# A two-layer attention, expert and LUT network: stages joined, layer norm's scaling moved behind the projection, and the order of VectorE's work changed

## The chip, the cores and the metric

One Trainium2 chip; the program runs on its 8 cores at once. Every core has TensorE (PE), VectorE (DVE), ScalarE (ACT), GpSimd (POOL) and SyncE (SP, which here only issues DMAs). The metric is the time of one execution on the device, in microseconds of the slowest core.

## The reference

The input x is (4, 512, 256). Two layers follow one another, each of the form `x = x + attention(xn) * silu(ffn(xn))` with `xn = layernorm(x)`, that is `(x - mean) / sqrt(var + eps)`.

- Layer 0 attends causally over 512 positions with 16 heads. Queries come from a latent of 128, keys and values from a latent of 64, and both have 64 rotated lanes. Its FFN is a mixture of 7 routed experts, of which each position takes the top 2 of `gate + gate_bias` with a softmax over the two unbiased logits, and one shared expert: `silu(u @ Wgate + bgate) * u @ Wdown + bdown`, with `u = x @ Wup + bup`.
- Layer 1 attends causally with 16 heads again, with a query latent of 192 and a key latent of 64, both RMS-normed: `c_q = rmsnorm(x @ w_q_down.T)`, `c_kv = rmsnorm(kv[:64])`. The 64 rotated lanes of the keys, `kv[64:]`, aren't normed and are common to all heads. Its FFN has 688 inner columns, and its three weights are `lut[index]`, with a table of 16 entries: `silu(x @ gate) * (x @ up) @ down`.

All arithmetic is fp32.

## The kernel before, in words

Each pair of cores shares a batch. In layer 0 each core computes all 512 positions; in layer 1 it computes keys for 512 and queries for its own two tiles of 128 (256 positions, picked by a mask called `swap`). Activations lie transposed, as [128, 2, 512]: 256 features in two slices (m or c, 0 and 1) over 128 partitions, with the positions in the row. A product in fp32 is three matmuls of fp32r halves (`matmul3`, L78 to L80): high by high, low by high, high by low. So every operand is first split: ACT copies the high half, DVE (or POOL) subtracts to get the low one.

The program is a row of stages. Each stage (`Stage`, L109 to L112) is one block with a hand-written program for each engine, and semaphores tie them. Leaving a block is a barrier of all engines. The stages are

1. heads of layer 0 (`heads`, layer 0), with the opening, 27 to 169 us,
2. the experts (`experts`), 170 to 269,
3. the stage between the layers (`between`, names that begin with `be_`), 270 to 305,
4. heads of layer 1 (`heads`, layer 1), 306 to 397,
5. the last FFN and the output (`finish`), 398 to 421.

**A head's round on DVE** (L1020 to L1079). A head h belongs to pair p = h // 2, and e = h % 2. For each tile of queries PE makes scores, DVE takes their negated maximum (`hd_negmax`, L1020), ACT takes the exponential (L938), and PE transposes it (L873). DVE issues the maxima of all tiles but the last, then `invert` or `normalise` of the head before, then (e = 1) the folds' subtractions (L394 to L400), then (e = 0) `turns` of the next pair, which rotates keys and queries (L1005 to L1014, with additions on POOL at L1107 in layer 0), then the last tile's maximum.

**The router** (`Router`, layer 0 only) finds the two experts of a position with 14 tiny DVE instructions for `vector_pick` (L664 to L671, twice), 7 for `vector_logits` (L676 to L680), and 8 for `vector_probs` (L686 to L693); its tiles are called `hd_route`. In the kernel before they stand at the ends of heads 0, 1, 2 and 5, behind the last tile's maximum and so ahead of the next head's first three maxima.

**The decoding of the LUT weights** is spread over all stages. There are 16 chunks of 288 columns. For a chunk, DVE prepares bit masks (`lut_prepare`, L278, L279, then four of L285), POOL makes 8 leaves (L294; in layer 1 POOL makes 4 and ACT the other 4, L303), and DVE selects among them by predicated copies (`lut_select`, L318): the first level in two pieces of 2x288, then levels 2 and 3. ACT and POOL split the result (L329, L337). The padding of 688 columns to 768 carries a fifth bit value, and one more predicated copy (L322) zeroes it in the last chunk. One chunk is decoded in the opening, 5 in the heads of layer 0, 3 in the experts, 1 in the stage between, and 6 in the heads of layer 1. In layer 1 the first piece of the first level stands at the head of `turns`, the second behind the last tile's maximum.

**The experts.** For each expert PE does `up`, `gate` and `down` (L78 to L80, 512 columns each), and ACT and DVE the split of what comes out (`moe_UH`, `moe_UL`, `moe_GH`, `moe_GL`). POOL splits the weights (L1212). At the end ACT takes silu of the sum (L1333), DVE multiplies it by the attention and adds x (L1392, L1395), each for halves of 256 positions.

**The stage between.** PE sums x over the features for the mean (L426), DVE centres (L438), ACT squares (L454), PE sums for the variance (L432), ACT takes logarithm and exponential for the inverse root (L460, L464), DVE multiplies (L445), ACT and DVE split (L468, L449), and PE projects keys (`be_k_ps`) and own queries. Then come the RMS norms. Beside them the attention's weights for layer 1 are folded in 8 pairs (`Folds`: PE L374 and L379, ACT L385 to L389, DVE L394 to L400); those past the fourth are loaded by SP when the buffer of an earlier one is free.

## Time and profile before

| what | value |
|---|---|
| runs | 423.82, 424.85, 426.55 us; median 424.85 |
| the profiled execution | 424.79 us |
| its span, from the first to the last instruction (core 5, the slowest) | 423.0 us |
| spans of the 8 cores | 418.8 to 423.0 us |
| busy share of the span: PE, DVE, ACT, POOL | 80%, 70%, 53%, 42% |
| mean granted TensorE clock, core 5 | 0.931 |

A timeline row gives the start in us, the duration in us (from the first start to the last end, where xN stands for N instructions in a row), the engine, the line of the kernel, the operation, and out<-in with shapes; in square brackets stands how long the engine was idle ahead of it, and what released it. "PEq" is PE's instruction queue. A window row gives the stretch, its length, the busy time and count of PE, PEld, DVE, ACT and POOL, the granted TensorE clock (1.00 is 2.4 GHz, 0.50 is 1.2 GHz), the DMA share and GB/s.

### The profile page before, as it was taken

To read this page: it belongs to the slowest core of one execution; us is meant where nothing else is said; L and a number is where in the kernel's file an instruction comes from. 1 tells how busy PE (TensorE), PEld (TensorE's weight loads), DVE (VectorE), ACT (ScalarE), POOL (GpSimd) and SP (SyncE) were. 2 spreads that over 40 slices of the span, in tenths; PEclk is the share of its full clock that TensorE was granted. 3 is DMA by queue.
4 is the path that set the end of the run, shared out by engine and by line. 5 is a ranking of instruction groups with operands and counts; after the bars stand their busy time and mean duration, and the time that the engine had idled before them with its cause. 6 is when DMAs were issued, how large, how long until landed. Compare 5 with 4: busy or idle time off the path is not lost. (4 is left out here: it accounts for less than half of the span.)

```text
span 423.0 us, 5950 instructions; the slowest of 8 cores (418.8 to 423.0 us)
## 1 busy us (share of the span) xinstructions
PE 338.7 (80%) x1772; PEld 240.2 (57%) x1772; DVE 298.2 (70%) x639; ACT 224.3 (53%) x570; POOL 176.5 (42%) x202
## 2 busy tenths in 40 slices
PE   5776959989889777999996978597778866667795
PEld 3553636556566443777774746465556544444595
DVE  2778885998888882029989888599546787777231
ACT  2733545665855654346272725344627666776430
POOL 1085234568778831429595941313002222324100
PEclk9989799999899979899999998778969999998899
DMA  7521003304331110414628150045000101000000
GB/s 198 142 64 44 19 2 101 88 3 102 83 107 40 41 35 6 134 68 149 222 78 239 40 187 7 2 121 191 2 0 7 34 17 30 13 24 17 11 1 25
DMA packets 17128, 28.48 MB, mean 67 GB/s; under 512 B 3172, under 2 KB 9664, under 8 KB 16968
## 3 DMA queue, kind: packets, MB, share of 16 engines
q1 hardware_dynamic: 15080, 26.04, 20.7%
q10 hardware_dynamic: 2016, 2.07, 1.8%
q8 instruction: 14, 0.23, 0.2%
q14 instruction: 18, 0.15, 0.1%
HBM read 27.78 MB, written 0.32 MB: 66 GB/s over the span
## 5 line engine op out<-in xcount | busy, mean ns | idle before, releaser
L294 POOL TENSOR_SCALAR all_lut_leaf<-all_lut_bit,all_lut_steps,all_lut_table 128x288 f32<-128x288 int32 x104 | 65.3, 642 | 47.7 <-DVE all_lut_bits L285 47.0
L938 ACT ACTIVATE hd_probs<-hd_s_ps,hd_negmax 128x128 f32<-128x128 f32 (+2 forms) x96 | 51.7, 544 | 58.2 <-DVE hd_negmax L1020 57.7
L318 DVE COPY_PREDICATED all_lut_leaf<-all_lut_bits,all_lut_leaf 128x576 f32<-128x576 uint8 x64 | 59.2, 944 | 17.4 <-ACT all_lut_leaf L303 10.8
L873 PE MATMUL hd_t_ps<-all_identity,hd_probs 128*128 128x128 f32 x256 | 41.7, 288 | 12.9 <-ACT hd_probsT L947 12.6
L1020 DVE TENSOR_REDUCE hd_negmax<-hd_s_ps 128x1 f32<-128x128 f32 (+2 forms) x96 | 44.6, 500 | 8.7 <-PE hd_s_ps L854 5.9
L873 PEld LDWEIGHTS hd_t_ps<-all_identity,hd_probs 128*128 128x128 f32 x256 | 30.0, 147 | 28.2 <-issue 22.1
L337 POOL TENSOR_TENSOR all_lut_weights_lo<-all_lut_leaf,all_lut_weights_hi 128x288 fp32r<-128x288 f32 x16 | 13.3, 833 | 71.0 <-ACT all_lut_weights_hi L329 71.0
L947 ACT ACTIVATE hd_probsT<-hd_t_ps 128x128 f32<-128x128 f32 (+1 forms) x64 | 25.4, 432 | 22.3 <-PE hd_t_ps L873 22.3
L852 PE MATMUL hd_s_ps<-at0i_KE,hd_QE 128*128 128x128 f32 (+3 forms) x64 | 27.3, 541 | 6.1 <-ACT hd_probs L938 3.2
L1111 POOL TENSOR_TENSOR head_outputs<-head_outputs_unsplit,head_outputs 128x512 fp32r<-128x512 f32 (+1 forms) x14 | 15.0, 1072 | 23.0 <-ACT head_outputs L953 22.7
L852 PE MATMUL hd_s_ps<-at0i_KO,hd_QO 128*128 128x128 f32 (+3 forms) x64 | 22.1, 455 | 2.6 <-ACT hd_probs L938 2.6
L1342 DVE SCALAR_TENSOR_TENSOR moe_UL<-moe_up_ps,moe_b_up,moe_UH 128x512 fp32r<-128x512 f32 x16 | 11.2, 741 | 18.4 <-ACT moe_UH L1294 18.4
L852 PE MATMUL hd_s_ps<-at_KE,hd_QE 128*128 128x256 f32 (+1 forms) x32 | 14.1, 523 | 11.8 <-ACT hd_probs L938 9.6
L881 PE MATMUL hd_o_ps<-hd_probsT,at0i_V 128*64 128x512 f32 (+3 forms) x128 | 21.1, 477 | 1.4 <-ACT hd_probsT L947 1.4
L852 PE MATMUL hd_s_ps<-at_KO,hd_QO 128*128 128x256 f32 (+1 forms) x32 | 14.8, 548 | 9.1 <-ACT hd_probs L938 9.1
L1307 ACT ACTIVATE moe_GH<-moe_G 128x512 fp32r<-128x512 f32 x16 | 9.6, 634 | 21.3 <-DVE moe_G L1366 21.3
L1107 POOL TENSOR_TENSOR hd_QE<-all_gate,hd_RS 64x512 f32<-64x512 f32 x7 | 11.0, 1568 | 20.2 <-DVE hd_RS L1008 19.4
L938 ACT ACTIVATION_READ_ACCUMULATOR hd_probs<-hd_s_ps,hd_negmax 128x1 f32 x96 | 19.1, 199 | 0.0
L78 PE MATMUL moe_down_ps<-moe_GH,moe_hi_down 128*128 128x512 f32 x32 | 13.0, 406 | 6.8 <-DVE moe_GL L1371 6.8
L852 PEld LDWEIGHTS hd_s_ps<-at0i_KE,hd_QE 128*128 128x128 f32 x64 | 13.1, 243 | 9.2 <-issue 7.8
L881 PEld LDWEIGHTS hd_o_ps<-hd_probsT,at0i_V 128*64 128x64 f32 x128 | 9.1, 147 | 14.1 <-issue 11.1
L1212 POOL TENSOR_TENSOR moe_lo_up<-at_moe_raw_up,moe_hi_up 128x512 fp32r<-128x512 f32 x8 | 10.3, 1283 | 15.9 <-ACT moe_hi_up L1288 15.9
(315 smaller groups left out, 980.8 us busy)
## 6 DMA issues: line engine op xcount, KB each, us to landing
weights_to_fold<-in_fold SPq DMA_DIRECT2D x8, 640.0 KB, 4.8
at0i_stage_fold<-in_fold SPq DMA_DIRECT2D x8, 448.0 KB, 5.1
at_moe_raw_up<-in_w_up SPq DMA_DIRECT2D x8, 256.0 KB, 5.3
at_moe_raw_gate<-in_w_gate SPq DMA_DIRECT2D x8, 256.0 KB, 5.3
at_moe_raw_down<-in_w_down SPq DMA_DIRECT2D x8, 256.0 KB, 4.0
all_lut_index<-in_index ACTq DMA_DIRECT2D x14, 144.0 KB, 3.3
head_outputs_unsplit<-inv_sums SPq DMA_DIRECT2D x14, 128.0 KB, 4.0
at0i_stage_plain<-in_plain SPq DMA_DIRECT2D x8, 192.0 KB, 4.8
```

Source lines behind the costliest of these rows:

```text
L78: nc.tensor.matmul(out, w_hi, x_hi, start=first, stop=False)
L294: nc.gpsimd.tensor_scalar(g["leaf"][:, i, :], g["bit0"][:], g["steps"][:, i:i + 1], g["table"][:, 2 * i:2 * i + 1], ALU.mult, ALU.add).the ...
L318: nc.vector.copy_predicated(at[:, part, 0, :], mask, at[:, part, gap, :]).then_inc(lut.level_done, 1)
L337: nc.gpsimd.tensor_tensor(g["LL"][:, cols], g["leaf"][:, 0, :], plain(g["LH"][:, cols]), ALU.subtract).then_inc(lut.lo, 1)
L852: nc.tensor.matmul(out, q[:, p % 2, i * P:(i + 1) * P], kk[:, p % st.kbuf, 0:SEES[i] * P], start=True, stop=False)
L873: mm = nc.tensor.transpose(t_ps[i % 2][:, j * P:(j + 1) * P], PR[:, h % BACK, starts[i] + j, :], ident[:])
L881: mm = nc.tensor.matmul(o_ps[e * LAT:(e + 1) * LAT, FIRST[j] * P:NQ], st.V[:, j, :], PT[:, e, j, FIRST[j] * P:NQ], start=j == 0, stop=j == ...
L938: nc.scalar.activation(PR[:, h % BACK, starts[i]:starts[i + 1], :], score(h, i).rearrange("p (j n) -> p j n", j=SEES[i]), ACT.Exp, bias=NM ...
L947: nc.scalar.activation(PT[:, h % 2, 0:SEES[i], i * P:(i + 1) * P], t_ps[i % 2][:, 0:SEES[i] * P].rearrange("p (j n) -> p j n", j=SEES[i]), ...
L1020: nc.vector.tensor_reduce(NM[:, h % BACK, i:i + 1], score(h, i), AX.X, ALU.max, negate=True).then_inc(s.max_done, 1)
L1111: nc.gpsimd.tensor_tensor(st.outs.lo[:, p, :], scaled(p), plain(st.outs.hi[:, p, :]), ALU.subtract).then_inc(s.o_lo, 1)
L1342: ins = V.scalar_tensor_tensor(out=UL[:, e % 2, m, :], in0=ups[e % 2][:, m, :], scalar=b_up[:, e, m:m + 1], in1=plain(UH[:, e % 2, m, :]), ...
```

## The change

1. **LUT.** The weights are stored with 688 columns instead of 768 each, so 15 chunks do; no padding value, no zeroing copy, and `lut_prepare` has 5 instructions instead of 6. The stage between the layers decodes no chunk. Layer 1 still has one chunk in each of its pairs 1 to 6.
2. **Select.** The first level is one predicated copy over 4x288 in the experts and in layer 1. In layer 1 it stands behind the last tile's maximum alone, not ahead of the turns. In layer 0 it stays in two pieces.
3. **Router.** Its work is cut in smaller parts, which stand behind `invert`, with all four (or three) earlier maxima issued: the highest value in heads 1 and 3, the pick in 2 and 4, logits in 5, probabilities in 8.
4. **Experts and the stage between are one block.** `between` no longer opens a stage; it returns the closing part of each engine's program, and it uses the experts' PSUM banks (`moe_up_ps`, `moe_gate_ps`, `moe_down_ps`) and memory laid over what is dead by then. There is no barrier between. PE folds pair 0 ahead of the last `down`, and pair 1 behind it. The last `down` runs slice by slice of the output, so that silu, product and sum go per slice m. The centred input is split and projected directly; the inverse root is multiplied in on the way out of PSUM: keys by `be_rstd`, own queries by `be_own_rstd`. POOL scales the rotation tables by it, multiplies and splits the own normed input for the last FFN, and casts the own mask. The logarithm and exponential of the RMS norms are taken for keys and for queries apart. Folds may use a spare PSUM bank for pairs 1, 3, 5 and 7 (before 1, 5, 7).
5. **Finish.** The last of the six tiles of the FFN has 48 rows.

```diff
-SELECTS = ((1, slice(0, 2)), (1, slice(2, 4)), (2, slice(0, 2)), (3, slice(0, 1)))
+FIRST_WHOLE, FIRST_LEFT, FIRST_RIGHT = (1, slice(0, 4)), (1, slice(0, 2)), (1, slice(2, 4))
-LUT_START, LUT_HEADS0, LUT_EXPERTS, LUT_BETWEEN, LUT_HEADS1 = 0, range(1, 6), range(6, 9), 9, range(10, 16)
+LUT_START, LUT_HEADS0, LUT_EXPERTS, LUT_HEADS1 = 0, range(1, 6), range(6, 9), range(9, 15)
...
-                if layer == 1 and p - 2 in chunk_of:
-                    lut_select(nc, dve, g, lut, chunk_of[p - 2], FIRST_HALF)
                 for i, kind in enumerate(KINDS_ROPED):
                     if kind == "key" and p - 2 in chunk_of:
-                        lut_select(nc, dve, g, lut, chunk_of[p - 2], FIRST_LEVEL)
+                        lut_select(nc, dve, g, lut, chunk_of[p - 2], FIRST_PIECES)
...
                     (normalise if h - 1 >= HEADS - 2 else invert)(h - 1)
+                if layer == 0:
+                    if h in (1, 3):
+                        router.vector_highest(nc, dve, h // 2)
+                    if h in (2, 4):
+                        router.vector_pick(nc, dve, h // 2 - 1)
+                    if h == 5:
+                        router.vector_logits(nc, dve)
+                    if h == 8:
+                        router.vector_probs(nc, dve)
...
                 maxes(h, TILES - 1)
-                if layer == 0:
-                    if h < 2:
-                        router.vector_pick(nc, dve, h)
-                    if h == 2:
-                        router.vector_logits(nc, dve)
-                    if h == 5:
-                        router.vector_probs(nc, dve)
...
+                if e == EXPERTS - 1:
+
+                    pe.wait_ge(s.glu_lo, DC * (e + 1))
+                    for m in range(DC):
+                        for c in range(DC):
+                            mm = weigh(down_ps, "down", e, m, c, GH[:, e % 2], GL[:, e % 2], False, c == DC - 1)
+                        mm.then_inc(s.down_ready, 1)
+                    return
...
+                if e == EXPERTS + 1:
+                    closing.tensor_first(pe)
                 if e >= 2:
                     down(e - 2)
+            closing.tensor(pe)
...
+        norm.scalar_square(nc, act, 0)
+        norm.scalar_centred_high(nc, act, 0)
+        norm.scalar_square(nc, act, 1)
+        norm.scalar_centred_high(nc, act, 1)
+        norm.scalar_rstd(nc, act)
...
+        dve.wait_ge(norm.sem.rstd_ready, HALVES)
+        dve.wait_ge(s.k_ready, HALVES)
+        nc.vector.tensor_tensor(CK[:], k_ps[0][:], norm.rstd[:], ALU.mult).then_inc(s.raw_k, 1)
...
+    def gpsimd(pool):
+        pool.wait_ge(norm.sem.rstd_ready, HALVES)
+        for table in (st.sin, st.cos):
+            nc.gpsimd.tensor_tensor(table[:], table[:], norm.rstd[:], ALU.mult).then_inc(s.tables_scaled, 1)
```

VectorE, head 0 of layer 0 and the start of head 1, before:

```order
L1020 TENSOR_REDUCE hd_negmax<-hd_s_ps 128x1
L664 MEMSET hd_route 128x32
L665 TENSOR_TENSOR hd_route<-at_moe_logits,at_moe_b_select 128x4x7
L666 TENSOR_REDUCE hd_route_row<-hd_route 128x4
L667 TENSOR_TENSOR hd_route<-hd_route,hd_route_row 128x32
L668 TENSOR_TENSOR hd_route<-hd_route,at_moe_lane 128x32
L669 TENSOR_REDUCE hd_route_row<-hd_route 128x4
L670 TENSOR_TENSOR hd_route<-hd_route,hd_route_row 128x32
L671 SCALAR_TENSOR_TENSOR hd_route<-hd_route 128x32
L1020 TENSOR_REDUCE hd_negmax<-hd_s_ps 128x1 x3
L1027 RECIPROCAL hd_inv_sums<-hd_sums 128x4
```

VectorE, the same place after:

```order
L1046 TENSOR_REDUCE hd_negmax<-hd_s_ps 128x1 x4
L1053 RECIPROCAL hd_inv_sums<-hd_sums 128x4
L686 MEMSET hd_route 128x32
L687 TENSOR_TENSOR hd_route<-at_moe_logits,at_moe_b_select 128x4x7
L688 TENSOR_REDUCE hd_route_row<-hd_route 128x4
L689 TENSOR_TENSOR hd_route<-hd_route,hd_route_row 128x32
```

The last maximum of head 0 and the first three of head 1 now stand in a row, and four of the router's eight instructions follow them, ahead of head 1's folds; the other four stand in head 2.

VectorE in layer 1, from the prepared masks of one pair to the select of the chunk (`hd_RS` and `all_gate` are the turned queries' parts, `hd_QE` and `hd_QO` the even and odd heads' queries), before:

```order
L1020 TENSOR_REDUCE hd_negmax<-hd_s_ps 128x1 x2
L1027 RECIPROCAL hd_inv_sums<-hd_sums 128x2
L318 COPY_PREDICATED all_lut_leaf<-all_lut_bits,all_lut_leaf 128x2x288
L1005 TENSOR_TENSOR hd_RS<-hd_pj_ps,loaded_ahead 128x256
L1006 TENSOR_TENSOR all_gate<-hd_pj_ps,loaded_ahead 128x256
L1008 STREAM_SHUFFLE hd_RS<-hd_RS 128x256
L1014 TENSOR_TENSOR hd_QE<-all_gate,hd_RS 64x256
L1014 TENSOR_TENSOR hd_QO<-all_gate,hd_RS 64x256
L1020 TENSOR_REDUCE hd_negmax<-hd_s_ps 128x1
L318 COPY_PREDICATED all_lut_leaf<-all_lut_bits,all_lut_leaf 128x2x288
L1020 TENSOR_REDUCE hd_negmax<-hd_s_ps 128x1
```

VectorE, the same place after:

```order
L1046 TENSOR_REDUCE hd_negmax<-hd_s_ps 128x1 x2
L1053 RECIPROCAL hd_inv_sums<-hd_sums 128x2
L1031 TENSOR_TENSOR hd_RS<-hd_pj_ps,loaded_ahead 128x256
L1032 TENSOR_TENSOR all_gate<-hd_pj_ps,loaded_ahead 128x256
L1034 STREAM_SHUFFLE hd_RS<-hd_RS 128x256
L1040 TENSOR_TENSOR hd_QE<-all_gate,hd_RS 64x256
L1040 TENSOR_TENSOR hd_QO<-all_gate,hd_RS 64x256
L1046 TENSOR_REDUCE hd_negmax<-hd_s_ps 128x1
L342 COPY_PREDICATED all_lut_leaf<-all_lut_bits,all_lut_leaf 128x4x288
L1046 TENSOR_REDUCE hd_negmax<-hd_s_ps 128x1
```

The first piece of the select has left its place ahead of the turns, and the whole level now follows the last maximum of the even head.

VectorE from the last product of the experts to the second centring (`moe_GL` is the low half of the last product), before:

```order
L1371 TENSOR_TENSOR moe_GL<-moe_G,moe_GH 128x512 x2
L1392 TENSOR_TENSOR all_gate<-all_gate,beside_folds 128x2x256 x2
L1395 TENSOR_TENSOR all_x<-all_gate,all_x 128x2x256 x2
L109 UNCONDITIONAL_BRANCH
L1521 UNCONDITIONAL_BRANCH
L1524 MEMSET be_ln_eps 128x1
L1525 MEMSET be_eps 128x1
L278 CAST all_lut_bits<-all_lut_index 128x288
L279 TENSOR_SCALAR all_lut_bit<-all_lut_index 128x288
L285 TENSOR_SCALAR all_lut_bits<-all_lut_bits 128x72 x4
L438 SCALAR_TENSOR_TENSOR all_gate<-be_mean_ps,all_x 128x2x256 x2
```

VectorE, the same place after:

```order
L1418 TENSOR_TENSOR moe_GL<-moe_G,moe_GH 128x512 x2
L1583 MEMSET be_ln_eps 128x1
L1584 MEMSET be_eps 128x1
L1586 TENSOR_SCALAR be_qnorm<-loaded_ahead 128x2
L1589 TENSOR_TENSOR be_WL<-loaded_ahead,be_WH 128x512 x2
L1440 TENSOR_TENSOR all_gate<-all_gate,beside_folds 128x512
L1442 TENSOR_TENSOR all_x<-all_gate,all_x 128x512
L1440 TENSOR_TENSOR all_gate<-all_gate,beside_folds 128x512
L1442 TENSOR_TENSOR all_x<-all_gate,all_x 128x512
L456 SCALAR_TENSOR_TENSOR all_gate<-moe_gate_ps,all_x 128x2x256 x2
L467 TENSOR_TENSOR all_normed_lo<-all_gate,all_normed_hi 128x2x256 x2
```

The projection weights are split ahead of the product and sum, the branches out of the one block and into the other are gone from here, with the preparation of a chunk, and the low half of the centred input follows the centring at once.

## Rows read from the trace of the kernel before

**Rows 1.** Windows of the span: busy time of each engine, granted clock.

```profile
186.00:266.00 80.00, 69.79 (x281) 52.47 (x279) 70.25 (x94) 40.91 (x72) 51.05 (x47) 0.98 0.38 122
266.00:306.00 40.00, 29.66 (x158) 22.07 (x158) 30.75 (x69) 21.26 (x48) 8.65 (x11) 0.83 0.27 84
331.00:342.00 11.00, 7.99 (x56) 5.42 (x54) 8.39 (x24) 7.52 (x22) 3.47 (x6) 1.00 0.09 27
```

**Rows 2.** Timeline of DVE, heads 0 to 2 of layer 0.

```profile
37.01 0.09 DVE L664 MEMSET hd_route<- 128x32 f32 x1
...
40.63 1.09 DVE L1020 TENSOR_REDUCE hd_negmax<-hd_s_ps 128x1 f32<-128x128 f32 x3
...
44.73 0.17 DVE L666 TENSOR_REDUCE hd_route_row<-hd_route 128x4 f32<-128x32 f32 x1
...
46.06 1.09 DVE L1020 TENSOR_REDUCE hd_negmax<-hd_s_ps 128x1 f32<-128x128 f32 x3
...
54.95 0.90 DVE L676 TENSOR_TENSOR hd_route<-hd_route,at_moe_logits 128x32 f32<-128x32 f32 x1
...
57.79 1.07 DVE L1020 TENSOR_REDUCE hd_negmax<-hd_s_ps 128x1 f32<-128x128 f32 x3
```

**Rows 3.** Timeline of DVE in later heads of layer 0.

```profile
61.27 1.32 DVE L318 COPY_PREDICATED all_lut_leaf<-all_lut_bits,all_lut_leaf 128x576 f32<-128x576 uint8 x2
...
78.71 0.34 DVE L686 TENSOR_TENSOR hd_route_row<-hd_route_row 128x4 f32<-128x4 f32 x1
...
81.48 1.09 DVE L1020 TENSOR_REDUCE hd_negmax<-hd_s_ps 128x1 f32<-128x128 f32 x3
...
100.61 2.58 DVE L318 COPY_PREDICATED all_lut_leaf<-all_lut_bits,all_lut_leaf 128x576 f32<-128x576 uint8 x2 [1.19 <-POOL all_lut_leaf L294]
```

**Rows 4.** Timeline of PE after head 0's maxima.

```profile
42.35 0.76 PE L852 MATMUL hd_s_ps<-at0i_KE,hd_QE 128*128 128x128 f32 x2 [3.24 <-ACT hd_probs L938]
```

**Rows 5.** Timeline of POOL: the last turn of head 0.

```profile
38.40 1.26 POOL L1107 TENSOR_TENSOR at0i_KO<-all_gate,hd_RS 64x512 f32<-64x512 f32 x1
```

**Rows 6.** Timeline of DVE in the experts, first of three selects.

```profile
197.68 3.65 DVE L318 COPY_PREDICATED all_lut_leaf<-all_lut_bits,all_lut_leaf 128x576 f32<-128x576 uint8 x2 [0.41 <-POOL all_lut_leaf L294]
```

**Rows 7.** Timeline of PE in the experts, its longest wait.

```profile
230.48 0.47 PE L78 MATMUL moe_down_ps<-moe_GH,moe_hi_down 128*128 128x512 f32 x1 [3.39 <-DVE moe_GL L1371]
```

**Rows 8.** Timeline of PE between the experts and layer 1.

```profile
262.85 0.44 PE L78 MATMUL moe_down_ps<-moe_GH,moe_hi_down 128*128 128x512 f32 x1
...
270.40 3.75 PE L426 MATMUL be_mean_ps<-all_x,all_ones 128*128 128x256 f32 x8 [4.55 <-PEq L112]
...
281.64 1.10 PE L374 MATMUL be_fold_ps<-weights_to_fold 128*128 128x64 f32 x8
...
284.18 0.36 PE L78 MATMUL be_k_ps<-all_normed_hi,be_WH 128*128 128x256 f32 x1 [0.85 <-DVE all_normed_lo L449]
...
306.04 0.36 PE L78 MATMUL hd_pj_ps<-at_latent_q_hi,at_w_latent_hi 128*128 128x256 f32 x1 [2.64 <-PEq L112]
```

**Rows 9.** Timeline of DVE over the same stretch.

```profile
267.81 1.28 DVE L1395 TENSOR_TENSOR all_x<-all_gate,all_x 128x512 f32<-128x512 f32 x2
...
281.14 1.29 DVE L445 TENSOR_TENSOR all_gate<-all_gate,be_rstd 128x512 f32<-128x512 f32 x2 [0.35 <-ACT be_rstd L464]
...
304.60 0.42 DVE L400 TENSOR_TENSOR at_plain_lo<-weights_to_fold,at_plain_hi 128x256 fp32r<-128x256 f32 x1
```

**Rows 10.** Timeline of ACT over the same stretch.

```profile
265.89 1.08 ACT L1333 ACTIVATE all_gate<-moe_down_ps 128x512 f32<-128x512 f32 x2 [3.40 <-PE moe_down_ps L80]
```

**Rows 11.** Timeline of DVE in layer 1: the select's first half.

```profile
329.05 0.81 DVE L318 COPY_PREDICATED all_lut_leaf<-all_lut_bits,all_lut_leaf 128x576 f32<-128x576 uint8 x1 [1.90 <-ACT all_lut_leaf L303]
```

**Rows 12.** Timeline of ACT in layer 1: first and last of six.

```profile
326.85 2.17 ACT L303 ACTIVATE all_lut_leaf<-all_lut_bit,all_lut_table,all_lut_steps 128x288 f32<-128x288 int32 x4
...
382.87 2.17 ACT L303 ACTIVATE all_lut_leaf<-all_lut_bit,all_lut_table,all_lut_steps 128x288 f32<-128x288 int32 x4
```

**Rows 13.** Waits at the select, idle time of DVE and its releasers.

```profile
  ACT all_lut_leaf L303: 10.8, 6
```

536 lines of the change are left out of this document (285 added, 251 removed).

## The prediction, made blind

> **What bounds the kernel now.** I read the stages first (windows), then the timelines of PE and DVE where PE is idle, then the waits. No engine bounds the whole. In the experts PE is busy 69.79 us of 80 and DVE 70.25 [rows 1]: PE has at most 10.2 to give back there. Between the experts and layer 1, 40 us hold 29.66 of PE and 30.75 of DVE at a mean granted clock of 0.83; that is a chain. Its links: the last `down` is issued from 262.85 [rows 8], silu starts at 265.89 [rows 10], the sum ends at 267.81 + 1.28 = 269.09 [rows 9], the mean starts at 270.40, the key projection at 284.18, and the first matmul of layer 1 at 306.04, behind PE's queue [rows 8]. From last `down` to layer 1: 43.2 us. In layer 1, 11 us hold 7.99 of PE, 8.39 of DVE and 7.52 of ACT [rows 1], so again a chain goes round: DVE stands idle 1.90 us ahead of a select, for ACT's leaves [rows 11], six times, 10.8 us in all [rows 13]. ACT's groups of leaves run from 326.85 to 382.87, six of them [rows 12], so a pair takes 56.02 / 5 = 11.2 us. In layer 0 a head's exponentials wait for maxima, and PE for them: 3.24 us at 42.35 [rows 4].
>
> **A. The router in layer 0.** Before, it stands ahead of three maxima four times: 37.01 to 40.63, 44.73 to 46.06, 54.95 to 57.79 [rows 2], 78.71 to 81.48 [rows 3]: 3.6 + 1.3 + 2.8 + 2.8 = 10.5 us, all in front of the maxima that the exponentials and PE wait for. After, the 29 instructions (same count) stand behind those maxima, and delay only folds, turns and the largest tile's maximum. What comes back on the path: head 1, four instructions beside POOL's turn, which ends at 38.40 + 1.26 [rows 5], less DVE's slot before the folds: 0.7. Head 2, the pick of 0.8 ahead of the turns: 0.9. Heads 3 and 4 fall in slots: 0. Head 5, the logits of 2.8, of which a slot takes 1.2: 1.6. Head 8, the probabilities of 2.8 ahead of turns and select, where DVE is idle 1.19 anyway, waiting for POOL's leaves [rows 3]: 1.6. Sum 4.8, so 10.5 - 4.8 = 5.7; I take 5.5. Bounds: if every part still delays the exponentials in its new place, except the 1.19 and as much at head 5, and head 0's wait of 3.24 goes [rows 4], 2.5; if only the turns' slots are filled, 7.5. The mask preparation is an instruction shorter per chunk; POOL's leaves, for which DVE waits, hide it there.
>
> **B. The experts.** Two pieces of a select without neighbour take 1.32 [rows 3], here 3.65 [rows 6], so 2.3 us of it are waiting, beside POOL's weight splits: two waits of about 1.2. One piece leaves one wait: 1.3 + 1.2 = 2.5, a gain of 1.15 a chunk; for three chunks 3.5, and a mask instruction less in each, so about 4. PE is late only where it waits for DVE, once 3.39 us [rows 7], so some of it is lost: I take 2.5. Bounds 0 (DVE waits as long for one piece) and 4.5.
>
> The Trainium skill ("SBUF — State Buffer", section "SBUF: two separate sides") has DVE and GpSimd share a port pair as an exclusive lock that is held for a whole instruction. By that rule one piece of 1.3 us also keeps POOL out for 1.3 us at a time, which speaks against the long copy where POOL is late; the row of 3.65 against 1.32 agrees with a wait per instruction, and by the rule the sum is the same 1.2 a chunk.
>
> **C. From the last `down` to layer 1.** I laid the new order out with durations of the old rows.
> - The fold of pair 0 stands first in PE's queue: 262.85 + 1.10 for its first half [rows 8] + about 0.55 for the second = 264.5. Before, it stood at 273.95, behind the mean; so it is moved, not added, and costs the sum 1.65 here.
> - `down` by slices: first slice at 266.05, second 267.5. Silu of the first (0.54, half of 1.08 [rows 10]) lies beside the second; product and sum 1.28 a slice [rows 9]. Last silu 268.1, last sum 269.5, which is 0.4 later than before.
> - The mean starts at 269.6 instead of 270.40, since the exit and its 1.3 us (269.09 to 270.40) are gone. It took 3.75 us for 8 matmuls at a granted clock of half (PE had been idle 4.55 us ahead of it [rows 8]). Now PE's idle time is under 1 us, as the fold of pair 1 fills it to 268.95; at full clock 1.9. Mean ready 271.5 instead of 274.15.
> - Centre 0.7, then ACT squares and copies the high half, DVE subtracts, with no wait for variance, logarithm, exponential and the normalising product of 1.29 at 281.14 [rows 9]. Key projection from 274.1 instead of 284.18 [rows 8]. This is the big step: 10.1 us.
> - Given back: behind the projection, DVE needs the root and now does everything that lay beside the chain: CK, own root, CQ, tables waited for from POOL (two products, 2 x 1.26 by [rows 5]), and folds 2 to 7, each three instructions of 0.42 on DVE (the last one at 304.60 [rows 9]) and three on ACT. Of these SP loads the last four, one behind another as buffers come free. My layout, an estimate: keys' latent at 285.2, folds 3 to 7 one behind another to 296.3, the last of them waiting for its load, exits of both blocks 1.3: first matmul of layer 1 at about 297.7, against 306.04 [rows 8]. Gain 8.3; I take 8.0.
> - Bounds: if the four loaded folds are the whole end and don't start earlier than they must, 3; if nothing of it is late and the 10.1 stays, 10. The work that was hidden and isn't any more: the fold of pair 0 (1.65), hidden before by the mean's chain.
>
> The Trainium skill ("TensorE: Matmul & The Clock Gate") has the clock drop when PE has been idle. The row at 270.40, half clock behind 4.55 us of idle, agrees. By it the mean's sums would come at full clock in the joined block; with them at half clock still, the term is 6.2.
>
> **D. Layer 1.** The turns no longer stand behind the leaves. Counted from the start of ACT's leaves at L: before, the select's first piece starts at L + 2.2 (329.05 to 326.85 [rows 11, 12]) and the turns at L + 2.9. After, turns from L + 0.25 to L + 2.25, the maximum to L + 2.93, the whole select L + 2.85 to L + 4.1 (leaves just done), next exponentials from L + 4.5, later levels near L + 7, masks to L + 8.2, and next leaves at L + 9.6 to 9.9. Gain 1.3 to 1.6 a pair for five pairs, plus 0.4 for the sixth, 0.2 for the first preparation, 0.5 for the zeroing copy of the last chunk: 8.5. The wait of 1.90 a time is not wholly won, as the select then delays the odd head's first maximum. Bounds: 5 (1 a pair) and 10 (the whole 10.8 less a little). Layer 1 decodes six chunks in both kernels, so none is added.
>
> **Nothing elsewhere.** The last FFN has the same matmuls with fewer rows; cost by columns: 0. The opening has one memset less on POOL: 0.
>
> Sum: 5.5 + 2.5 + 8.0 + 8.5 = 24.5. Against the profiled execution, 424.79 - 24.5 = 400.3; the median of the runs is 424.85, so the same.
>
> **Rivals.**
> R1, layer 1's chain goes round elsewhere: the exponentials and PE's transposes take the wait's place, as no engine there is over 8.39 of 11 but each waits for another. Then D is 2, and the time 406.8. For it: a chain that loses one wait often has a second just behind. Against: it is DVE that is busiest, and its wait has one releaser, six times [rows 13].
> R2, the router only moves: each part delays the turns as it did the maxima, and the turns are needed by the next head. Then A is 0: 405.8. For it: DVE has 29 instructions as before. Against: PE's 3.24 [rows 4].
> R3, the junction's end is set by the folds' loads: C is 3: 405.3. For it: they come one behind another. Against: SP waits for folds 0 to 3, and PE makes the first two of these now ahead of the mean, some 9 us earlier than the fold at 281.64 [rows 8].
> R4, slower: short DVE instructions each wait for a POOL instruction in their new places. Place: the router beside POOL's leaves, seven POOL instructions new in the junction (tables, own product, mask), the long select beside the leaves. Price: a router instruction that took 0.2 takes 0.9 to 1.1 (54.95 [rows 2]): 29 x 0.8 = 23; seven POOL instructions of 1.26 [rows 5]: 9; six selects at 3.65 instead of 1.3: 14. All of it 46 us. From about half (24.5) it makes the kernel slower; at two thirds, 31 us, the time is 424.8 - 24.5 + 31 = 431.3. Against: only those that meet a running POOL instruction wait, and POOL is busy 8.65 of 40 us in the junction [rows 1].
> That the change doesn't do what it says (the clock stays at half, or the barrier's time returns as a wait for `added`) is inside C's bounds.
>
> **How the numbers follow.** Forecast 0.63, R1 0.12, R2 0.08, R3 0.12, R4 0.05. The forecast's own terms all at their low ends give 424.8 - 10.5 = 414.3, all at their high ends 424.8 - 32 = 392.8; they hardly all fall one way, so its own range is 395 to 407. With the rivals and with costs in the junction that no row shows, 392 to 411. A difference of 1% (4.2 us) is about what a measurement of this kernel can tell from no change. Faster needs a gain of 4.2 of 24.5, which R1, R2 and R3 together still leave (24.5 - 6.5 - 5.5 - 5.0 = 7.5); only R4 ends it. Faster 0.94, within 1% 0.03, slower 0.03.
>
> **What would show it.** In the changed profile: no router instruction ahead of three maxima, and PE's wait at 42.35 near 1; the experts' selects near 2.5; the first `moe_gate_ps` with `all_ones` at full clock, about 1.9 for 8; 11 us from last `down` to key projection instead of 21.3; last `down` to layer 1 about 35; leaves of ACT in layer 1 9.7 us apart and DVE's wait for them under 0.3. Wrong, if the leaves stay 11 apart (R1), if heads 1 to 8 take as long (R2), if DVE idles on a load near the end of the junction (R3), or if tiny DVE instructions take 0.9 and more beside POOL (R4).

## The result, and the profile after

The changed kernel takes 398.63 us (median of 4 runs, 397.27 to 400.25), the kernel before on the same chip 425.6: a ratio of 0.937, with a 95% interval of 0.932 to 0.942. In a later comparison on another chip the unchanged files gave 397.81 and 0.933 (0.927 to 0.938).

The page of the changed kernel, busy time and share of the span:

```profile
span 395.3 us, 5894 instructions; the slowest of 8 cores (388.4 to 395.3 us)
...
PE 327.9 (83%) x1772; PEld 234.8 (59%) x1772; DVE 283.1 (72%) x604; ACT 223.5 (57%) x571; POOL 181.1 (46%) x197
```

The stretches between marks that both programs have on PE (the first instruction of the experts; the first instruction behind `down` of the expert before the last; the first query product of layer 1; the first product of the last FFN), on the slowest core of each:

| stretch | before | after | change | forecast |
|---|---|---|---|---|
| start and heads of layer 0 | 170.2 | 159.6 | -10.6 | -5.5 (A) |
| experts | 92.6 | 90.4 | -2.2 | -2.5 (B) |
| last down to layer 1 | 43.2 | 39.9 | -3.3 | -8.0 (C) |
| heads of layer 1 | 92.4 | 82.2 | -10.2 | -8.5 (D) |
| last FFN and output | 24.6 | 23.3 | -1.3 | 0 |
| span | 423.0 | 395.3 | -27.7 | -24.5 |

On these cores two terms are as forecast within 2 us, two are off by about 5 us in opposite directions. The sum alone would have hidden that. The cores differ, though, and the profile above is of the slowest one. Over the eight cores of each of the two profiles the medians of the stretches change by -10.3, -2.3, -3.3, -12.5 and -1.2, and the median span falls from 420.6 to 391.6. So layer 1 gained more than the table says: it takes 79.2 us on cores 0, 1 and 2 and 82.2 on core 5, the one in the table, while all cores need 92.2 to 92.4 before.

**Layer 0.** DVE in heads 0 and 1, the place of [rows 2]:

```profile
36.88 1.67 DVE L1046 TENSOR_REDUCE hd_negmax<-hd_s_ps 128x1 f32<-128x512 f32 x4
38.46 0.17 DVE L1053 RECIPROCAL hd_inv_sums<-hd_sums 128x4 f32<-128x4 f32 x1
38.59 0.09 DVE L686 MEMSET hd_route<- 128x32 f32 x1
...
39.61 1.09 DVE L689 TENSOR_TENSOR hd_route<-hd_route,hd_route_row 128x32 f32<-128x32 f32 x1
```

The four maxima are issued in a row, and the router's parts stand behind the reciprocal. PE's wait of 3.24 us [rows 4] has become one of 1.15 on PE's timeline:

```profile
40.75 0.46 PE L880 MATMUL hd_s_ps<-at0i_KE,hd_QE 128*128 128x128 f32 x2 [1.15 <-issue]
```

**Experts.** On DVE's timeline the select of [rows 6] is one copy now, and takes 2.46 us instead of 3.65:

```profile
187.08 2.46 DVE L342 COPY_PREDICATED all_lut_leaf<-all_lut_bits,all_lut_leaf 128x1152 f32<-128x1152 uint8 x1 [1.03 <-issue]
```

**The closing part.** PE's timeline, the places of [rows 8]:

```profile
249.99 1.00 PE L392 MATMUL moe_up_ps<-weights_to_fold 128*128 128x64 f32 x8
...
256.86 1.97 PE L444 MATMUL moe_gate_ps<-all_x,all_ones 128*128 128x256 f32 x8 [0.87 <-DVE all_x L1442]
...
261.28 0.47 PE L82 MATMUL moe_gate_ps<-all_normed_hi,be_WH 128*128 128x256 f32 x1
...
277.28 1.94 PE L392 MATMUL moe_up_ps<-weights_to_fold 128*128 128x64 f32 x8 [3.92 <-DVE at_folded L415]
...
283.91 1.97 PE L392 MATMUL moe_up_ps<-weights_to_fold 128*128 128x64 f32 x8
...
289.85 0.55 PE L82 MATMUL hd_pj_ps<-at_latent_q_hi,at_w_latent_hi 128*128 128x256 f32 x1 [2.92 <-PEq L116]
```

The mean runs at full clock, 1.97 us for what took 3.75. From the end of the expert before the last it is 11.3 us to the key projection (249.99 to 261.28), where it was 21.3. From there to layer 1 it is 28.6 us, where it was 21.9: most of the gain is given back. The place is PE's wait of 3.92 us ahead of fold 5, for DVE. DVE's timeline there:

```profile
271.48 1.17 DVE L418 TENSOR_TENSOR at_plain_lo<-weights_to_fold,at_plain_hi 128x256 fp32r<-128x256 f32 x1
272.57 1.76 DVE L1626 SCALAR_TENSOR_TENSOR beside_folds<-beside_folds,loaded_ahead,be_rms_rstd 128x512 f32<-128x512 f32 x1
274.25 2.23 DVE L1632 SCALAR_TENSOR_TENSOR be_CQ<-be_CQ,be_qnorm,be_rms_rstd 128x256 f32<-128x256 f32 x2
```

And POOL's, over the same time:

```profile
271.10 1.27 POOL L1649 TENSOR_TENSOR at_KE<-beside_folds 64x512 f32<-64x512 f32 x1 [5.56 <-DVE beside_folds L1623]
272.44 1.34 POOL L1650 TENSOR_TENSOR at_KO<-beside_folds 64x512 f32<-64x512 f32 x1
273.84 0.96 POOL L1652 CAST all_own_mask_bf<-loaded_ahead 128x512 bf16<-128x512 f32 x1
274.76 1.43 POOL L1655 TENSOR_TENSOR at_own_normed<-at_own_normed,be_own_rstd 128x512 f32<-128x512 f32 x1
```

The fold's last subtraction takes 1.17 us (0.42 in [rows 9]), the key latent 1.76, the query latent 2.23, each beside an instruction of POOL. Earlier in this part DVE takes 0.93 us (at 263.47) and 1.75 us (at 264.33) for two more subtractions, while POOL scales the rotation tables from 262.83 to 265.53; their like take 0.42 and 0.68 elsewhere in it. The windows show the second half of the loss, the granted clock (the number behind the five engines):

```profile
270.00:275.00 5.00, 2.83 (x18) 1.84 (x16) 5.00 (x9) 2.48 (x7) 3.77 (x4) 1.00 0.62 189
275.00:280.00 5.00, 2.72 (x12) 2.08 (x12) 4.97 (x13) 3.44 (x8) 1.19 (x1) 0.56 0.34 128
280.00:285.00 5.00, 5.00 (x23) 3.92 (x22) 2.58 (x7) 2.35 (x7) 1.33 (x1) 0.50 0.02 3
285.00:290.00 5.00, 2.08 (x10) 1.17 (x10) 1.38 (x4) 1.07 (x3) 0.00 (x0) 0.50 0.01 2
295.00:300.00 5.00, 4.97 (x18) 3.87 (x19) 1.39 (x5) 1.32 (x4) 0.00 (x0) 0.55 0.00 0
```

PE is busy only 2.83 and 2.72 us of two windows of 5. The clock falls inside PE's wait, and from 276 on it is at its lower level, 0.50, until near 300, well into layer 1, though PE is busy all of 280 to 285. A fold's first half takes 1.81 to 1.97 us instead of 1.00.

**Layer 1.** ACT's timeline, its first and last group of leaves, the places of [rows 12]:

```profile
311.14 2.17 ACT L328 ACTIVATE all_lut_leaf<-all_lut_bit,all_lut_table,all_lut_steps 128x288 f32<-128x288 int32 x4
...
356.45 2.17 ACT L328 ACTIVATE all_lut_leaf<-all_lut_bit,all_lut_table,all_lut_steps 128x288 f32<-128x288 int32 x4
```

DVE's timeline around a select, the place of [rows 11]:

```profile
311.74 0.42 DVE L1031 TENSOR_TENSOR hd_RS<-hd_pj_ps,loaded_ahead 128x256 f32<-128x256 f32 x1 [0.29 <-PE hd_pj_ps L84]
...
314.53 0.69 DVE L1046 TENSOR_REDUCE hd_negmax<-hd_s_ps 128x1 f32<-128x512 f32 x1 [0.70 <-PE hd_s_ps L884]
315.13 1.45 DVE L342 COPY_PREDICATED all_lut_leaf<-all_lut_bits,all_lut_leaf 128x1152 f32<-128x1152 uint8 x1
...
318.83 0.40 DVE L310 TENSOR_SCALAR all_lut_bits<-all_lut_bits 128x72 int32<-128x72 int32 x3
```

The groups are (356.45 - 311.14) / 5 = 9.06 us apart instead of 11.2. DVE begins the turns at 311.74, while ACT still makes leaves, and is idle for them 0.9 us once, where it was 10.8 in six waits [rows 13]. The spacing is the same on the other cores; what differs between them is the start of the stretch, where the clock is at 0.50 and 0.55 in the first 10 us of core 5 and at 0.65 and 1.00 on cores 0 and 1.

### The profile page after: what moved, and what is told of

Read it like the earlier page. It is cut to its first block and busy times, and to the rows that moved or that the text cites. A ratio compares the mean times of both kernels' runs of the same rounds, so it can differ in the third digit from the quotient of the medians.

```text
span 395.3 us, 5894 instructions; the slowest of 8 cores (388.4 to 395.3 us)
## 1 busy us (share of the span) xinstructions
PE 327.9 (83%) x1772; PEld 234.8 (59%) x1772; DVE 283.1 (72%) x604; ACT 223.5 (57%) x571; POOL 181.1 (46%) x197
## 3 DMA queue, kind: packets, MB, share of 16 engines
q1 hardware_dynamic: 15080, 26.04, 21.9%
## 5 line engine op out<-in xcount | busy, mean ns | idle before, releaser
L319 POOL TENSOR_SCALAR all_lut_leaf<-all_lut_bit,all_lut_steps,all_lut_table 128x288 f32<-128x288 int32 x96 | 60.1, 642 | 34.9 <-DVE all_lut_bits L310 32.1
L966 ACT ACTIVATE hd_probs<-hd_s_ps,hd_negmax 128x128 f32<-128x128 f32 (+2 forms) x96 | 51.6, 545 | 37.6 <-DVE hd_negmax L1046 36.8
L342 DVE COPY_PREDICATED all_lut_leaf<-all_lut_bits,all_lut_leaf 128x576 f32<-128x576 uint8 (+2 forms) x50 | 52.2, 1055 | 8.8 <-POOL all_lut_leaf L319 4.2
L901 PE MATMUL hd_t_ps<-all_identity,hd_probs 128*128 128x128 f32 x256 | 40.4, 281 | 10.8 <-ACT hd_probsT L975 9.6
L901 PEld LDWEIGHTS hd_t_ps<-all_identity,hd_probs 128*128 128x128 f32 x256 | 29.0, 143 | 25.2 <-issue 16.6
L355 POOL TENSOR_TENSOR all_lut_weights_lo<-all_lut_leaf,all_lut_weights_hi 128x288 fp32r<-128x288 f32 x15 | 12.3, 823 | 46.4 <-ACT all_lut_weights_hi L347 46.4
L880 PE MATMUL hd_s_ps<-at0i_KE,hd_QE 128*128 128x128 f32 (+3 forms) x64 | 24.1, 488 | 4.0 <-POOL at0i_KO L1133 2.9
L1389 DVE SCALAR_TENSOR_TENSOR moe_UL<-moe_up_ps,moe_b_up,moe_UH 128x512 fp32r<-128x512 f32 x16 | 11.2, 741 | 19.4 <-ACT moe_UH L1339 19.4
L1137 POOL TENSOR_TENSOR head_outputs<-head_outputs_unsplit,head_outputs 128x512 fp32r<-128x512 f32 (+1 forms) x14 | 17.1, 1223 | 16.8 <-ACT head_outputs L981 16.5
L909 PE MATMUL hd_o_ps<-hd_probsT,at0i_V 128*64 128x512 f32 (+3 forms) x128 | 19.0, 439 | 1.4 <-ACT hd_probsT L975 1.4
L880 PE MATMUL hd_s_ps<-at_KO,hd_QO 128*128 128x256 f32 (+1 forms) x32 | 13.4, 503 | 6.2 <-ACT hd_probs L966 6.2
L1245 POOL TENSOR_TENSOR moe_lo_up<-at_moe_raw_up,moe_hi_up 128x512 fp32r<-128x512 f32 x8 | 11.3, 1410 | 15.9 <-ACT moe_hi_up L1333 15.9
L1413 DVE TENSOR_TENSOR moe_G<-moe_UP,all_gate 128x512 f32<-128x512 f32 x16 | 17.1, 1105 | 0.1
```

Of the source, the lines that this page charges most:

```text
L319: nc.gpsimd.tensor_scalar(g["leaf"][:, i, :], g["bit0"][:], g["steps"][:, i:i + 1], g["table"][:, 2 * i:2 * i + 1], ALU.mult, ALU.add).the ...
L342: nc.vector.copy_predicated(at[:, part, 0, :], mask, at[:, part, gap, :]).then_inc(lut.level_done, width // 2 if level == 1 else 1)
L355: nc.gpsimd.tensor_tensor(g["LL"][:, cols], g["leaf"][:, 0, :], plain(g["LH"][:, cols]), ALU.subtract).then_inc(lut.lo, 1)
L880: nc.tensor.matmul(out, q[:, p % 2, i * P:(i + 1) * P], kk[:, p % st.kbuf, 0:SEES[i] * P], start=True, stop=False)
L901: mm = nc.tensor.transpose(t_ps[i % 2][:, j * P:(j + 1) * P], PR[:, h % BACK, starts[i] + j, :], ident[:])
L909: mm = nc.tensor.matmul(o_ps[e * LAT:(e + 1) * LAT, FIRST[j] * P:NQ], st.V[:, j, :], PT[:, e, j, FIRST[j] * P:NQ], start=j == 0, stop=j == ...
```

## The experiments

Times are medians; each ratio is to the kernel before, on the same chip. Stretches are those of the table above, read from each kernel's own profile.

### The router alone, on the kernel before

```diff
+                if layer == 0:
+                    if h in (1, 3):
+                        router.vector_highest(nc, dve, h // 2)
+                    if h in (2, 4):
+                        router.vector_pick(nc, dve, h // 2 - 1)
+                    if h == 5:
+                        router.vector_logits(nc, dve)
+                    if h == 8:
+                        router.vector_probs(nc, dve)
...
-                if layer == 0:
-                    if h < 2:
-                        router.vector_pick(nc, dve, h)
-                    if h == 2:
-                        router.vector_logits(nc, dve)
-                    if h == 5:
-                        router.vector_probs(nc, dve)
```

With it go the cut of `vector_pick` in two, and the move of ACT's two exponentials for the router from head 3 to head 6.

> The kernel before with the router's parts alone in their new places. Theory 1 (its instructions stood in front of the maxima, on the path of every head's exponentials): most of what layer 0's heads gained in the joint change comes back, 8 to 10.5 us, time about 416, and PE's wait after head 0's maxima (3.24 us before) falls under 1. Theory 2 (the gain in those heads came from TensorE's clock, which was at half in two stretches for a reason that the router doesn't touch): under 3 us, time 422 or more, clock of the stretch 41 to 58 us still near 0.80. My prediction's own term was 5.5, time about 419.

Measured: 415.24 us, 0.979 (0.977 to 0.982). The experts start at 160.4, 9.8 us earlier, and PE's wait of 3.24 us is 0.65. That is theory 1, and most of the -10.6. By the medians of the eight cores it is 8.1 us of 10.3; the other 2 us come from something else in this stretch of the changed kernel, which no run separates. The clock moves too: it was 0.80 and 0.90 in the windows 41 to 58 and 58 to 75 before, and by this kernel's windows it is 1.00:

```profile
41.00:58.00 17.00, 14.36 (x76) 9.40 (x76) 16.27 (x42) 11.87 (x39) 6.65 (x5) 1.00 0.12 35
58.00:75.00 17.00, 16.57 (x101) 10.47 (x98) 13.74 (x40) 11.29 (x36) 9.76 (x13) 1.00 0.36 95
```

So part of theory 2 holds, but as a consequence: nothing but the router's place was changed, and with PE's wait the half clock behind it went.

### The changed kernel without a router

```diff
-                    if h in (1, 3):
-                        router.vector_highest(nc, dve, h // 2)
-                    if h in (2, 4):
-                        router.vector_pick(nc, dve, h // 2 - 1)
-                    if h == 5:
-                        router.vector_logits(nc, dve)
                     if h == 8:
-                        router.vector_probs(nc, dve)
+                        nc.vector.memset(moe.probs[:], 1.0)
```

> The changed kernel without the router: DVE's 29 instructions and ACT's two exponentials are left out, and every expert gets the weight 1. What it saves against the changed kernel is what the router still costs in its new places. Theory P (my prediction's: heads 1, 2, 5 and 8 pay back 0.7, 0.9, 1.6 and 1.6): 4.8 us less, 393.8, and the experts begin 4 to 5 us earlier than at 159.6. Theory S (the new places are slots; heads 1 to 5 pay nothing, and only the probabilities in head 8, ahead of the turns, still cost): 1 to 2 us less, 396.6 to 397.6, the reciprocals of heads 0 to 6 where the changed kernel has them (38.5, 43.3, 52.0, 57.6, 66.5, 72.4) within 0.5 us, and a step of 1 to 2 us at the reciprocal of head 8.

Measured: 393.69 us, 0.927 (0.926 to 0.929); the total is the one of theory P. The places are not. The experts start at 158.51, 1.1 us earlier than in the changed kernel, and DVE's timeline has the reciprocals of heads 5 and 8 there, in the changed kernel:

```profile
72.42 0.17 DVE L1053 RECIPROCAL hd_inv_sums<-hd_sums 128x4 f32<-128x4 f32 x1
...
98.43 0.16 DVE L1053 RECIPROCAL hd_inv_sums<-hd_sums 128x4 f32<-128x4 f32 x1
```

And here, without a router:

```profile
71.25 0.17 DVE L1053 RECIPROCAL hd_inv_sums<-hd_sums 128x4 f32<-128x4 f32 x1
...
96.22 0.16 DVE L1053 RECIPROCAL hd_inv_sums<-hd_sums 128x4 f32<-128x4 f32 x1
```

On these two cores the router costs 0.5 us up to head 4 (65.99 for 66.47), 1.2 up to head 5 and 2.2 up to head 8, of which 1.1 is left where the experts start. Counted from each core's own first reciprocal, the medians of the eight cores are 0.1, 0.8 and 1.1 us. Neither is the 4.8 that I had put back: theory S.

The total of 4 to 5 us doesn't contradict that, since it counts the slowest core of each execution. In the four executions of each kernel the slowest core's span is 395.3 to 398.2 us in the changed kernel and 391.5 to 392.3 here, but the median core's is 391.1 to 393.0 and 389.9 to 391.2. The profiled slowest cores differ mostly in the layer 1 stretch, 80.1 us here instead of 82.2, with the same program. There the clock comes back earlier (0.70 and 0.66 in the first 10 us, where the changed kernel has 0.50 and 0.55). On the slowest cores that stretch lies between 79.7 and 82.2 in all kernels here that are built on the changed one, and the experts of those with the router start between 159.0 and 162.9, so the total of such a kernel can't be read to less than 2 us.

### The order of the select alone, in layer 1 of the kernel before

```diff
-                if layer == 1 and p - 2 in chunk_of:
-                    lut_select(nc, dve, g, lut, chunk_of[p - 2], FIRST_HALF)
...
-                    placed = () if p + 1 == PAIRS else (FIRST_LEVEL if layer == 0 else FIRST_HALF)
+                    placed = () if p + 1 == PAIRS or layer == 1 else FIRST_LEVEL
```

> The kernel before with one thing changed: in layer 1 both pieces of a select's first level stand behind the last maximum of the even head, none ahead of the turns. The copies stay two of 2x288. Theory 1 (the wait for ACT's leaves in front of the turns was what made the round long): ACT's leaves come 9.1 to 9.5 us apart instead of 11.2, time lower by 8 to 10, about 416. Theory 2 (the long single copy gives the gain): under 2 us, leaves 11 us apart.

Measured: 415.85 us, 0.980 (0.978 to 0.982); ACT's leaves 9.68 us apart (327.24 to 375.66, five pairs); layer 1 84.6 us instead of 92.4. Theory 1, though the leaves are 0.2 us further apart than its range. DVE's timeline in one pair:

```profile
330.73 1.48 DVE L318 COPY_PREDICATED all_lut_leaf<-all_lut_bits,all_lut_leaf 128x576 f32<-128x576 uint8 x2
...
334.46 1.12 DVE L285 TENSOR_SCALAR all_lut_bits<-all_lut_bits 128x72 int32<-128x72 int32 x4
```

Both pieces together take 1.48 us, the single copy of the changed kernel 1.45 (315.13 above), so here one copy is worth nothing. Between 9.68 and 9.06 another 0.6 us a pair is left. The masks have the size for it: four instructions take 1.12 us, and the changed kernel's three 0.40 (318.83 above). The fourth writes over the words that the other three read, and the kernel makes it wait for their semaphores. I had called that instruction nothing, as hidden. No run takes it out by itself, so this part is read from the rows and not shown by an experiment.

### Two copies again, in the changed kernel

```diff
-                    lut_select(nc, dve, g, lut, chunk_of[p - 1], FIRST_LEVEL)
+                    lut_select(nc, dve, g, lut, chunk_of[p - 1], FIRST_PIECES)
...
-                    lut_select(nc, dve, g, lut, chunk_of[e - 1], FIRST_LEVEL)
+                    lut_select(nc, dve, g, lut, chunk_of[e - 1], FIRST_PIECES)
```

> The changed kernel with the select's first level in two copies of 2x288 again, at the places of the changed kernel, in the experts and in layer 1. Theory 1 (a copy waits once for POOL, so two copies wait twice): the selects in the experts take 3.65 us instead of 2.5, that stage 1.5 to 3 us longer; in layer 1 a pair is 0.1 to 0.3 us longer; time up by 2.5 to 4, 401 to 402.5. Theory 2 (the long copy is no better, as it holds POOL out as long): time within 1 us of 398.6.

Measured: 398.66 us, 0.939 (0.935 to 0.942), not to be told from the changed kernel. In the stage it is told: the experts take 92.6 us, as before the change, instead of 90.4, and the first select on DVE's timeline is in two pieces of 3.65 us together:

```profile
186.38 3.65 DVE L342 COPY_PREDICATED all_lut_leaf<-all_lut_bits,all_lut_leaf 128x576 f32<-128x576 uint8 x2 [0.97 <-POOL all_lut_leaf L319]
```

So theory 1 holds for the experts, and all of term B is the single copy. In layer 1 it isn't so: ACT's leaves are (358.07 - 312.74) / 5 = 9.07 us apart with two copies too. The time, for which 2.5 to 4 us more were expected, doesn't show the 2.2 us of the experts.

### Where the closing part's gain went

Three theories: L, POOL's instructions hold DVE's; H, PE's waits drop its clock; M, the loads of the last four folds set the end.

**POOL's work behind the query latent.**

```diff
+        pool.wait_ge(s.own_lo, 1)
+        pool.wait_ge(s.taken, 2)
+        pool.wait_ge(s.q_done, 1)
+        nc.gpsimd.tensor_tensor(own.XN[:], own.XN[:], own_rstd[:].unsqueeze(1).to_broadcast([P, DC, OWN]), ALU.mult).then_inc(s.own_normed, 1)
+        pool.wait_ge(s.own_normed, 1)
         pool.wait_ge(s.roped, 2)
...
-        pool.wait_ge(s.own_lo, 1)
-        pool.wait_ge(s.taken, 2)
-        nc.gpsimd.tensor_tensor(own.XN[:], own.XN[:], own_rstd[:].unsqueeze(1).to_broadcast([P, DC, OWN]), ALU.mult).then_inc(s.own_normed, 1)
```

> The changed kernel, in which POOL's work in the closing part (own product, the keys' two sums, the mask) waits until DVE has made the query latent (q_done). Nothing is left out. Theory L (POOL's instructions hold DVE's, which took 1.76 and 2.23 us where 0.75 and 0.88 are usual; PE then idles 3.9 us, and its clock falls): from the fold ahead of the last down to the first matmul of layer 1 it takes 39.9 us now, and 33 to 35 in this kernel; the clock stays full there; time 392 to 394 where the changed kernel has 398.6. Theory M (the loads of the last four folds set the end): less than 1 us, 398. Theory H (the clock alone, whoever waits): as L only if PE's gap closes.

Measured: 398.07 us, 0.937 (0.934 to 0.940): no gain, 40.5 us for the closing part instead of 39.9. L's sum fell, but not its mechanism. DVE's two latents took 0.75 and 0.87 us. What follows on DVE's timeline:

```profile
277.71 1.13 DVE L418 TENSOR_TENSOR at_plain_lo<-weights_to_fold,at_plain_hi 128x256 fp32r<-128x256 f32 x1
278.76 1.76 DVE L1637 TENSOR_TENSOR at_latent_q_lo<-be_CQ,at_latent_q_hi 128x512 fp32r<-128x512 f32 x1
280.44 1.55 DVE L1600 COPY at_own_x<-all_x 128x256 f32<-128x256 f32 x2
282.03 2.13 DVE L1604 COPY_PREDICATED at_own_x<-loaded_ahead,all_x 128x256 f32<-128x256 int32 x2
```

And on PE's, the transposition of the values ahead of fold 6, and fold 6:

```profile
279.76 1.12 PE L497 MATMUL moe_gate_ps<-all_identity,beside_folds 128*128 128x128 f32 x4
...
284.95 1.94 PE L392 MATMUL moe_up_ps<-weights_to_fold 128*128 128x64 f32 x8 [4.08 <-DVE at_folded L415]
```

The same POOL instructions now hold the query's low half and the copy of own x, which stand ahead of fold 4 on DVE. PE's wait, 4.08 us, is ahead of fold 6. The clock falls all the same, and it does so before that wait: the transposition took 0.66 us at full clock in the kernel before (300.99), and takes 1.12 at half here. Ahead of it PE had waited 0.53 and 1.23 us, for folds 4 and 5.

**A filler on PE.**

```diff
         folds.tensor(nc, pe, 4, 4)
+        pe.wait_ge(s.log_k, 1)
+        for _ in range(FILL):
+            nc.tensor.matmul(mk_ps[:], g["ones"][:], SQK, start=True, stop=True)
         folds.tensor(nc, pe, 5, 5)
```

> The changed kernel with seven more matmuls of 512 columns on PE behind fold 4, where it idles 3.9 us; their result isn't used. Theory H (the idle time drops the clock, and folds 5 to 7 then take 3 us of PE each instead of 1.65): clock of the last 15 us of the closing part near 1.00 instead of 0.50 to 0.56, that part 3 to 4 us shorter, time about 395. Theory L (DVE held by POOL is the whole cost): the same time, 398 to 399, though the clock is full. Theory M (loads): the same time, with PE waiting for a DMA.

> The changed kernel with three more products of 512 columns behind fold 4 instead of seven (each is two instructions of some 0.45 us, so 2.7 us instead of 6.3, in a wait of 3.9 us). Theory H: seven overshot the wait, so PE came to fold 5 some 3 us late; with three it doesn't, the clock still stays full, and the time is 2 to 3 us lower still than with seven (394.2), about 391.5. If the wait that is left is enough to drop the clock, or if DVE ends the part anyway, it is the same as with seven or worse.

Measured with seven: 394.17 us, 0.929 (0.927 to 0.932), the closing part 37.6. With three: 392.48 us (median of three executions; a fourth took 396.71), 0.925 (0.920 to 0.929), the closing part 36.3. The clock with seven, by windows:

```profile
271.00:276.00 5.00, 4.51 (x25) 2.71 (x25) 5.00 (x9) 3.12 (x8) 3.12 (x3) 1.00 0.67 196
276.00:281.00 5.00, 5.00 (x13) 2.18 (x12) 4.97 (x11) 2.79 (x7) 1.84 (x2) 1.00 0.43 147
281.00:286.00 5.00, 5.00 (x41) 3.78 (x39) 3.28 (x9) 3.31 (x10) 1.32 (x1) 1.00 0.01 3
```

Theory H, as far as the clock's price goes: DVE is held as before (its instructions of 1.17, 1.76 and 2.23 us are within 0.02 of that), the clock is at 1.00 with three too (276 to 286), and the part is 2.3 and 3.6 us shorter by the clock alone. Theory M falls, since PE never waited for a DMA in this part. The difference between seven and three is 1.3 us in the part, less than the 2 to 3 expected, and not resolved in the times.

**Folds first on DVE and ACT; and both moves.**

```diff
         folds.vector(nc, dve, 3, 3)
+        folds.vector(nc, dve, 4, 4)
         dve.wait_ge(s.q_hi, 1)
         nc.vector.tensor_tensor(st.QL[:], CQ[:], plain(st.QH[:]), ALU.subtract)
+        folds.vector(nc, dve, 5, 5)
         take(g["X"], own.X, 2)
-        for p in range(4, PAIRS):
+        for p in (6, 7):
```

ACT's order follows it: folds 3 and 4, the high half of the query latent, fold 5, and only then the rest.

> The changed kernel; in the closing part DVE and ACT take folds 4 and 5 out of PSUM ahead of the query latent's low half, the copy of own x and the keys' copies. POOL as in the changed kernel. Theory H (the cost is the clock that falls in PE's wait ahead of fold 5; that wait ends with fold 3 and isn't touched here): PE still waits 3.9 us there and folds 5 to 7 stay at half clock, time within 1.5 us of the changed kernel, 396 to 398. Theory D (what counts is only how much work stands on DVE ahead of the last folds): 3 us less, 394.

> Both moves together: POOL's work waits for q_done, and DVE and ACT take folds 4 and 5 first. Theory H: with POOL's work alone put off, PE's gap only moved from fold 5 to fold 6 (4.1 us), since POOL then held DVE's QL and own x, which stood ahead of fold 4. Here neither gap is over 2 us, the clock stays at 1.00 to the end of the closing part, and from the fold ahead of the last down to layer 1 it takes 33 to 35 us instead of 39.9: time 391 to 393. Theory D: the two moves add up to what each gives alone, 0 and 3.

Measured: folds first alone 396.06 us, 0.933 (0.930 to 0.936), the closing part 39.9, as without; both moves 393.12 us, 0.925 (0.919 to 0.930), the closing part 35.9. So the two moves do more together than the sum of each. Theory H had forecast that, but for a reason that did not occur: the clock was to stay up, and it fell, by the windows of the kernel with both, and the part missed its 33 to 35 us. What the two moves took away is PE's long wait; the waits of 0.54 and 1.23 us ahead of folds 4 and 5 are left, and the clock fell behind them, with PE busy again:

```profile
274.69 1.08 PE L392 MATMUL moe_up_ps<-weights_to_fold 128*128 128x64 f32 x8 [1.23 <-DVE at_folded L415]
```

The windows of the same kernel:

```profile
270.00:275.00 5.00, 3.24 (x21) 2.18 (x20) 4.66 (x12) 3.94 (x11) 0.95 (x1) 1.00 0.88 230
275.00:280.00 5.00, 5.00 (x27) 3.65 (x26) 5.00 (x8) 3.39 (x8) 4.78 (x5) 0.61 0.32 105
```

**Both moves, and fillers in the gaps.**

```diff
+        pe.wait_ge(s.log_k, 1)
+        for _ in range(1):
+            nc.tensor.matmul(mk_ps[:], g["ones"][:], SQK, start=True, stop=True)
         folds.tensor(nc, pe, 4, 4)
+        for _ in range(1):
+            nc.tensor.matmul(mk_ps[:], g["ones"][:], SQK, start=True, stop=True)
         folds.tensor(nc, pe, 5, 5)
```

One more product stands ahead of fold 7, and two behind it.

> The changed kernel with both moves of the run before (POOL's work waits for q_done; folds 4 and 5 first on DVE and ACT), and with five products of 512 columns more on PE, whose result isn't used: one ahead of fold 4, one ahead of fold 5, one ahead of fold 7, two behind it. Theory H: with the moves alone PE still stood idle 0.5 and 1.2 us ahead of folds 4 and 5, the clock fell to 0.61 at 275 us and stayed at 0.50 into layer 1. With the gaps filled it stays at 1.00 to the end of the closing part: 33 us from the fold ahead of the last down to layer 1 (35.9 without), and layer 1 0.5 to 1.5 us shorter; time 390 to 391. If DVE is the bound of the closing part by now, only layer 1 gains, and the time is 392 to 393.

> The changed kernel as it is, on the chip and beside the runs of the version above: 0.937 of the kernel before, 397 to 399, for the comparison of the two.

Measured: 391.74 us, 0.919 (0.914 to 0.924); the changed kernel beside it 397.81, 0.933 (0.927 to 0.938). This version beats both kernels, the changed one by 6.1 us of the medians. From the moves alone (0.925, on another chip) its time can't be told. The clock stays up, by its windows:

```profile
270.00:275.00 5.00, 4.92 (x27) 2.89 (x23) 4.66 (x12) 3.99 (x11) 0.90 (x1) 1.00 0.80 248
275.00:280.00 5.00, 4.90 (x34) 3.20 (x34) 5.00 (x8) 3.89 (x10) 4.78 (x5) 1.00 0.25 85
280.00:285.00 5.00, 3.13 (x14) 1.38 (x13) 3.89 (x11) 1.27 (x4) 0.45 (x1) 1.00 0.00 0
```

The closing part is 35.5 us, only 0.4 less than without fillers, and the forecast of 33 missed: DVE is busy 4.66 and all 5.00 us of the windows from 270 to 280. It is the bound there now. Layer 1 is 80.0 us, against 81.0 with the moves alone; but by the medians of the eight cores it is 80.0 and 79.8, so no gain there is shown. Behind PE's wait of 2.49 us at the end of the block the clock falls here too, to 0.63 and 0.69 in the two windows from 285 to 295.

**POOL last, to measure the lock.**

```diff
         pool.wait_ge(s.tables_scaled, 2)
+        pool.wait_ge(folds.sem.plain_lo_done, PAIRS)
         pool.wait_ge(s.roped, 2)
```

ACT's copy of the own normed input, which needs POOL's product, goes behind ACT's last fold with it.

> The changed kernel with POOL's five last instructions of the closing part behind DVE's last fold, and ACT's copy of the own normed input with them: a measurement of the lock, not a better version. Nothing is left out. From the fold ahead of the last down to DVE's last fold it takes 38.2 us in the changed kernel. Theory L (DVE held by POOL): DVE's instructions take 0.42, 0.75, 0.88, 0.69, 0.49 and 0.79 again, and this stretch is 3 to 4 us shorter for DVE and up to 4 more if the clock stays up, 30 to 35. Theory H without L: the stretch stays at 37 to 38. The 6 us of POOL then come at the end, so the time itself rises to 398 to 402.

Measured once: 397.8 us; the closing part is 43.0 with POOL's work at its end. From 249.74 to the end of DVE's last fold at 284.4 it is 34.6 us, where the changed kernel has 38.2. DVE's timeline has the instructions that took 1.76 and 2.23 us, and the query's low half:

```profile
272.04 0.75 DVE L1626 SCALAR_TENSOR_TENSOR beside_folds<-beside_folds,loaded_ahead,be_rms_rstd 128x512 f32<-128x512 f32 x1 [0.39 <-ACT be_rms_rstd L1562]
272.70 0.88 DVE L1632 SCALAR_TENSOR_TENSOR be_CQ<-be_CQ,be_qnorm,be_rms_rstd 128x256 f32<-128x256 f32 x2
...
274.49 0.69 DVE L1637 TENSOR_TENSOR at_latent_q_lo<-be_CQ,at_latent_q_hi 128x512 fp32r<-128x512 f32 x1
```

This is theory L, and 3.5 us of the stretch. None of them is the clock, which fell here as well, as early and as far as in the changed kernel (0.55 for 0.56):

```profile
275.00:280.00 5.00, 5.00 (x25) 3.33 (x23) 3.75 (x12) 3.10 (x9) 0.00 (x0) 0.55 0.23 66
```

PE's wait ahead of fold 5 is 1.27 us here, not 3.92. So the fall of the clock doesn't need POOL's hold on DVE: the waits that are left without it are enough. POOL's two products for the tables, which held DVE 0.5 and 1.1 us at 263 to 266, stand where they stood; no run moves them.

## Why the prediction was right, and where it wasn't

The time was forecast at 400.3 and measured at 398.6. That is partly luck: A was 5 us too small, D 2 to 4 and C 5 us too large, so the errors nearly cancelled.

- **A, router.** The mechanism held: removed were the gaps ahead of the maxima. The step that failed is what comes back on the path: 0.7 + 0.9 + 0 + 1.6 + 1.6 = 4.8. The kernel without a router shows 1.2 up to head 5 and 2.2 up to head 8 on the slowest cores, 0.8 and 1.1 by the medians. The placement behind the reciprocal delays folds and turns, and these had more slack than the single idle slots that I counted. About 2 us of the term come with the changed kernel and not with the router's place; their source is open. Nor had I counted the clock in heads 1 to 4, which came back by itself with PE's wait. Rival R2 (no gain by moving) is refuted.
- **B, experts.** Right in mechanism and size: 2.2 for 2.5. Two copies cost the 2.2 us again, and the copy took 2.46 us for the 2.5 that I worked out. Of the 1.2 us a copy, PE felt 0.7 a chunk.
- **C, junction.** Its first half was right: `down` to key projection 11.3 us, forecast 11; the mean at full clock in 1.97, forecast 1.9. Its second half failed in the step "My layout", which ends at 297.7 and so 4.7 us too early. It took durations of DVE that have no POOL beside them, while four of POOL's five late instructions run just beside the latents; POOL held DVE 3.5 us. And it has no term for the clock, which fell in the middle and costs 2.3 to 3.6. The second is no consequence of the first, as the clock fell with POOL put last too. The two don't add up either: with both moves and the fillers the part is 4.4 us shorter, and DVE is its bound. I had R3's number (3, measured 3.3) for a reason that is refuted: not the loads. Of R4's mechanism the junction's share happened (I priced it at up to 9, it was 3.5, and 1.6 more of DVE's time beside the tables' products), outside my sum. The router's share hardly did: three of its instructions took 0.88 to 1.09 us, where four had taken 0.90 to 1.23 before.
- **D, layer 1.** The mechanism held: the wait for the leaves is gone. The term was sized at 8.5, with an upper bound of 10, and measured 10.2 on the slowest core and 12.5 by the medians. The step that was mis-sized is the gain of 1.3 to 1.6 us a pair: the leaves are 2.1 us closer (11.20 to 9.06). The order alone gives 1.5 of it, as forecast. For the other 0.6 I had no term in layer 1; the mask instruction, 0.7 us on a DVE that is the busiest engine now (9.33 of 10 us, 315 to 325), accounts for it by the rows. R1 is refuted.
- **Nothing elsewhere** missed 1.3 us in the last FFN. The two profiles there differ in the granted clock, 0.82 before and 1.00 after in the first 9.6 us. In the execution of the kernel before itself, core 0 has 1.00 in that place, and its stretch is 23.0 us. So it is the clock at the end of layer 1, and none of the change; the prediction's 0 stands for the work. What sets that clock is open.

The rule of the Trainium skill ("SBUF — State Buffer", section "SBUF: two separate sides"), of the port pair that VectorE and GpSimd lock for a whole instruction, agrees with the traces here: the instructions shown above with two operands from SBUF took 1.13 to 1.76 us each beside POOL (2.13 and 2.23 for two in a row) and 0.41 to 0.75 with POOL put last (0.79 and 0.88 for two), while the folds' subtractions that read PSUM took 0.40 to 0.42 in both. I had used it for the select, and not in the sum for the instructions that the change gave to POOL.

## What to carry to other kernels

When work is moved to POOL, look up in the order which of DVE's instructions with operands from SBUF will stand beside it, and price each of these by the length of POOL's instruction; putting POOL's work off only helps when what it then collides with isn't ahead of something that PE waits for. A wait of PE can be dearer than its length, since the clock was at half behind it for up to 20 us here; a few products without a use, in a wait that can't be removed, can pay. Removing the longest wait need not save the clock: waits of 0.5 and 1.2 us were enough to lose it in three kernels here. And compare a forecast with a result stretch by stretch, as a right total can stand on wrong terms; and on more cores than the slowest, which was 4 us longer than the median one in the changed kernel's profile.

## What the runs showed of the hardware that I had not expected

- Behind PE's wait of 3.92 us the granted clock stayed at 0.50 from 276 to near 300 us, over a window in which PE was busy 5.00 of 5 us. In the version with both moves and fillers it was 1.00 to 285 us.
- The clock fell as early with waits of 0.5 and 1.2 us in place of the long one, in the kernels with both moves and with POOL last: 0.61 and 0.55 in the window 275 to 280, in which PE was busy all 5.00 us, behind one in which it was busy 3.24 of 5. With waits of 0.48, 1.15 and 0.56 us and three products between, in the smaller filler, it stayed at 1.00.
- Three independent mask instructions of 128x72 take 0.40 us; a fourth that overwrites their source, and waits for their semaphores, brings it to 1.12.
- Putting POOL's instructions off among other instructions of DVE with operands from SBUF didn't lower what they cost: 0.75 + 1.01 + 1.35 = 3.1 us in the changed kernel, beside four of them (1.17, 1.76, 2.23 less 0.42, 0.75, 0.88), and 0.71 + 1.07 + 1.06 + 1.34 = 4.2 us put off, beside all five (1.13, 1.76, 1.55, 2.13 less 0.42, 0.69, 0.49, 0.79).
